# FFN stage of a slot-attention and mixture-of-experts kernel: the next group's normalized slots and first queries are turned two chunks further back in each engine's order

## The diff under test

Three numbers place the steps. Before, TensorE turned the next group's normalized slots after chunk 18 and took the first queries after chunk 21; ScalarE copied the turned slots at chunk 19 and squared them at chunk 20; the queries were turned after chunk 27. Now the turn stands after chunk 20, the copy at 21, the squares at 22, the queries after chunk 23 and their turn after chunk 29, with what hangs on those (sum of squares, scaling, casts) two chunks further back as well. GpSimd's order and VectorE's `normalize` (chunk 15) stay; on VectorE only the low part of the first queries moves.

```diff
-        QUERIES_AT, TURN_Q_AT = 5 * HC + 1, 6 * HC + 3
+        NORMED_AT, QUERIES_AT, TURN_Q_AT = 5 * HC, 5 * HC + 3, 7 * HC + 1
...
-                    if more and n == 4 * HC + 2:
+                    if more and n == NORMED_AT:
                         turn_normed(nth(i + 1, LNT_PER, RT))
                     if more and n == QUERIES_AT:
                         first_queries(i + 1)
...
                             rows_hi(i + 1, 0)
                         if e >= 1 and c == 1:
                             rows_hi(i + 1, e)
-                        if n == 4 * HC + 3:
+                        if n == NORMED_AT + 1:
                             copy_cols(hflat, gru_ps[:, 1], nth(i + 1, LNT_PER, RT))
                         if n == QUERIES_AT - 1:
```

## What the kernel has to compute

```python
def _L0_xattn_ref(slots, P, Wq, Wk, Wv, gru_wih, gru_whh, ...):
    Pn = rmsnorm(P, input_norm_w)
    k_proj, v_proj = Pn @ Wk.T, Pn @ Wv.T
    for _ in range(3):
        sn = rmsnorm(slots, slot_norm_w)
        q_proj = sn @ Wq.T
        scores = jnp.einsum('bkd,bmd->bkm', q_proj, k_proj) * SCALE
        attn = softmax(scores, axis=-2)
        attn = attn / (jnp.sum(attn, axis=-1, keepdims=True) + EPS)
        updates = jnp.einsum('bkm,bmd->bkd', attn, v_proj)
        slots = gru_cell(updates, slots, ...)
    return slots

def _L0_ffn_ref(x, router_w, w1, w2):       # 8 experts, the best 2 of each row count
    ...
    for eid in range(e):
        w = sum of the row's top-2 weights that name expert eid
        h = gelu(x_flat @ w1[eid].T)
        out = out + w[:, None] * (h @ w2[eid].T)
    return out

x = x + _L0_xattn_ref(_layernorm(x), ctx_1024, ...)
x = x + _L0_ffn_ref(_layernorm(x), router_w, w1, w2)
```

## Where the time went without the edit

| what | value |
|---|---|
| device time, median of 3 runs | 711.61 us (711.41 to 712.81) |
| the profiled execution, its own time | 711.82 us |
| its span | 710.1 us |
| busy share: TensorE, VectorE, GpSimd, ScalarE | 84%, 83%, 68%, 65% |
| chain that ended last: VectorE, TensorE, issue, GpSimd, ScalarE | 44%, 24%, 13%, 9%, 6% |
| GELU of one chunk on ScalarE, third FFN stage | 0.54 us |
| TensorE's wait in front of the turn of the first queries, third FFN stage | 0.56 us |

### One profiled run, no edit

The page is one execution under the profiler, slowest core; times in us unless marked ns, Lnnn a source line. Parts: engine busy times, 40 slices in busy tenths (PEclk is TensorE's granted clock), DMA queues, the critical chain, the costliest instruction groups (busy, mean ns, idle before and its releaser), DMA issues.

```text
span 710.1 us, 27566 instructions
## 1 busy us (share of the span) xinstructions
PE 598.8 (84%) x11916; PEld 537.3 (76%) x11916; DVE 589.3 (83%) x1310; ACT 458.1 (65%) x893; POOL 481.6 (68%) x420
## 2 busy tenths in 40 slices
PE   0476799996989799996979799996989899996897
PEld 0365799994768799995768699985768789996575
DVE  4787899997875899997874899998776899997575
ACT  2677576764867367765766367665766467764685
POOL 4343488876787488887788378886789288885221
PEclk9968999997999999997999999999899999999799
DMA  9956200003796700003696700003595400000000
GB/s 182 218 144 172 57 5 4 4 3 101 140 196 108 189 4 5 4 4 102 136 181 126 189 5 3 4 4 92 106 214 104 89 5 4 4 5 2 1 2 14
DMA packets 86852, 52.00 MB, mean 73 GB/s; under 512 B 75907, under 2 KB 80659, under 8 KB 86731
## 3 DMA queue, kind: packets, MB, share of 16 engines
q1 hardware_dynamic: 86731, 50.23, 33.0%
HBM read 30.29 MB, written 0.92 MB: 44 GB/s over the span
## 4 chain that ended last, share of the span: by engine, by line
DVE 44%; PE 24%; issue 13%; POOL 9%; ACT 6%; DMA 2%; SPq 1%; DVEq 0%; ACTq 0%; POOLq 0%
DVE score_ps L1293 8%; PE score_ps L579 6%; DVE soft L1288 5%; DVE top L1282 5%; DVE inv_sum L1340 5%; PE upd_ps L568 3%; DVE rden L1303 3%; PE score_ps L594 3%; POOL ctx_rstd L982 3%; PE score_ps L568 3%; DVE ctx_rows L1121 2%; DVE ssq L1105 2%; DMA ctx_raw<-in_ctx_dram 2%; POOL ctx_raw L986 2%; DVE score_ps L1297 2%
## 5 line engine op out<-in xcount | busy, mean ns | idle before, releaser
L1045 POOL TENSOR_TENSOR attn<-soft,attn 125x672 f16<-125x672 f32 x96 | 140.8, 1468 | 43.1 <-ACT attn L858 43.1
L1061 POOL TENSOR_TENSOR soft<-soft,rden 125x672 f32<-125x672 f32 x88 | 115.7, 1315 | 47.3 <-DVE rden L1303 47.3
L502 PE MATMUL score_ps<-qk,ctx_cols 128*128 128x56 f16 x3456 | 106.4, 188 | 9.8 <-DVE rden L1303 6.8
L579 PEld LDWEIGHTS score_ps<-w_t,hidden 128*112 128x112 f32 x768 | 98.4, 182 | 13.9 <-ACT hidden L938 4.4
L502 PEld LDWEIGHTS score_ps<-qk,ctx_cols 128*128 128x128 f16 x3456 | 97.9, 96 | 11.0 <-issue 9.6
L579 PE MATMUL score_ps<-w_t,hidden 128*112 128x128 f32 x768 | 101.0, 278 | 3.1 <-ACT hidden L938 3.1
L858 ACT CAST attn<-soft 125x672 f16<-125x672 f32 x96 | 71.2, 745 | 44.2 <-POOL soft L1061 41.9
L871 ACT ACTIVATE soft<-soft 125x672 f32<-125x672 f32 x96 | 73.0, 761 | 26.2 <-DVE soft L1288 25.9
L986 POOL TENSOR_TENSOR ctx_raw<-ctx_raw,ctx_rstd 125x1536 f32<-125x1536 f32 x24 | 67.8, 2824 | 29.0 <-DVE ctx_rstd L1117 26.4
L516 PE MATMUL upd_ps<-attn,ctx_rows 126*128 126x56 f16 x2304 | 76.5, 188 | 8.3 <-DVE h L1335 5.1
L1293 DVE TENSOR_REDUCE score_ps<-soft 125x12 f32<-125x672 f32 x96 | 81.4, 848 | 1.7 <-ACT soft L871 1.2
(11 more groups left out here) (184 smaller groups left out, 1332.0 us busy)
## 6 DMA issues: line engine op xcount, KB each, us to landing
ctx_raw<-in_ctx_dram SPq DMA_DIRECT2D x24, 672.0 KB
soft<-in_L_ffn_w_dram SPq DMA_DIRECT2D x16, 256.0 KB, 3.3
attn<-in_ctx_dram SPq DMA_DIRECT2D x4, 672.0 KB
soft<-in_ctx_dram SPq DMA_DIRECT2D x3, 672.0 KB
ctx_raw<-in_ctx_dram SPq DMA_DIRECT2D x24, 78.0 KB
x_in<-in_x_dram SPq DMA_DIRECT2D x4, 224.0 KB, 3.2
out_dram<-acc SPq DMA_DIRECT2D x4, 224.0 KB, 3.0
hidden<-in_ctx_dram SPq DMA_DIRECT2D x1, 672.0 KB
```

Source lines behind the costliest of these rows:

```text
L502: mm = pe.matmul(score_ps[:, 2 * (s % 2) + c // HALF, o:o + SLOTS], ctx_cols[:, b, cp, c, :], qk[:, g, qp, (b % GROUP) * SLOTS:(b % GROUP ...
L579: mm = pe.matmul(score_ps[0:ROWS, 2 + e % 2, t * D:(t + 1) * D], hidden32[:, n % HRING, t * ROWS:(t + 1) * ROWS], w2_t[:, e, c * D:(c + 1) ...
L1045: nc.gpsimd.tensor_tensor(attn[0:TP, s % 3, LO], soft[0:TP, s % 4], attn[0:TP, s % 3, HI], ALU.subtract).then_inc(attn_ready, 1)
L1061: nc.gpsimd.tensor_tensor(a, a, rden[0:TP, s % 2].unsqueeze(2).to_broadcast([TP, CHUNKS, SLOTS]), ALU.mult).then_inc(soft_ready, 1)
```

## Measured

Change in run time: +2.0%.

The changed kernel takes 726.19 us (median of 6 runs, 724.17 to 727.81); the kernel before took 712.04 us in 6 runs beside and ahead of it. The ratio is 1.0197, 95% interval 1.018 to 1.0215: about 14 us slower. The profiled execution took 725.55 us, with a span of 723.8 us.

A forecast was written before the change was run, and what follows sets the result against it. TensorE was taken to carry the path in the FFN stage. Per stage 2.4 + 1.6 - 0.6 = 3.4 us, over three stages 10 us, gave a forecast of 721.2 us, range 716.5 to 724.5.

The forecast's parts named there:

- GpSimd holds the cast: ScalarE, FFN stage: the cast of context rows 5 waits for GpSimd, stays put ending at 540.17, and delays copy and squares.
- The stall forecast: TensorE, before the first queries: reached near 536, squares ready at about 541.8, so a wait of five to six microseconds.
- what the gap gave: TensorE, turn of the slots: two chunks fill the gap, removing the 2.24 us stall; low clock after it estimated at 1.5 us.
- the chunk behind them: TensorE, chunk 24 after the queries: starts at about 543.5 instead of 541.12, 2.4 us late.
- the wait at the turn of the queries: TensorE, before the queries' turn: the 0.56 us wait should vanish because ScalarE is then ahead; 0.6 us gained per stage.
- the low clock behind the new stall: TensorE, after the wait for squares: low clock costs 1.5 to 2 us more per stage on the path; 1.6 summed.
- The way to a faster kernel: FFN stages: GpSimd early enough, copy not held; each wins 2.24 us stall and 1.5 us clock; about 700.5 us; faster 0.04.
- late queries are the main cost: FFN stages, experiments' rival B: late queries and their turn cost by themselves; 720 us or more with copy and squares ahead.
- The milder form: TensorE, after the new stall: the clock does not fall, kernel takes about 717 us; no separate chance given.

## Review

### Why the prediction was right and where it was wrong

**The main cause, as measured.** The change put two short ScalarE steps, the copy of the turned slots (0.5 us) and their squares (0.6 us), behind ScalarE's cast of context rows 5, which waits 4.8 us for GpSimd. TensorE, which needs the squares for the next group's first queries, stands still 5.9 us in each of three FFN stages, and its clock falls to 1.2 GHz and is slow to come back. With the copy and the squares put ahead of that cast, and all else of the change kept, the kernel took 708.99 us, 0.53% less than the kernel before; the change as made took 726.19 us, 1.97% more.

**Right: GpSimd holds the cast.** The prediction said that the cast would not move, since nothing speeds up GpSimd, and that TensorE would come to the queries near 536 and wait there. In the third stage, with the shift of the two earlier stages (9.14 us) taken off, the cast started at 538.69, against 538.70 before, TensorE stood still from 535.7 on, and the squares were ready at 550.65 - 9.14 = 541.5 us; 541.8 was forecast. The stall forecast was five to six microseconds; measured was 5.9.

**Right: what the gap gave did not last.** The old stall of 2.24 us at the turn of the slots vanished, and so did the low clock behind it. TensorE ran two chunks (2.9 us) ahead and then waited for a moment that GpSimd sets. Net, the queries started 2.1 us too late in each stage: 14.12 us later in the third, less 9.14 of shift, less 2.88 for the two chunks already done. The forecast was 2.4 for the chunk behind them.

**Right: the wait at the turn of the queries.** It was to vanish: 0.56 to 0.64 us before, none after.

**Wrong: the low clock behind the new stall.** The prediction put it at 1.5 to 2 us per stage and took 1.6. It measured 2.6, 3.6 and 3.5 us, 9.7 in all, found by keeping TensorE busy through the stall with matmuls that nothing reads: the kernel then took 715.09 us. The size is that of the old stall of 2.24 us, behind which the clock was low for only some 3.4 microseconds. But there the clock fell only about when TensorE started again, or up to some 1.2 us later; behind 5.9 us it was already down before work resumed, and it stayed down for 5.4, 7.5 and 7.2 us of the work that follows. With the measured terms the sum is 3 x (2.1 + 3.2 - 0.6) = 14.1 us, where 14.0 was measured between the traces; with 1.6 for the clock it is 9.3. This one term put the forecast of 721.2 us, and its upper bound of 724.5, too low. (Three times the predicted 3.4 us on top of 711.61 is 721.8, not 721.2; the slip is small beside the 4.8 us that the term lacked.)

The Trainium skill, "TensorE: Matmul & The Clock Gate", section "What's actually happening", says that "the default state is throttled, and activity releases the throttle". The traces agree in that the clock came back only behind renewed work, and stayed at 1.00 with matmuls in the gap. Its section "HAM oscillation — how this bites in real kernels" tells of work that starts at the lower rate behind each wait for data; here the wait is for ScalarE, and in the third stage 0.50 was already granted in the last 2.7 us of it (548.00 to 550.70).

**The rivals.** The way to a faster kernel was named as a copy that is not held, at about 700.5 us. Without the hold the kernel was faster, but by less, 708.99 us: TensorE next meets the GELU behind the same cast and waits 1.29 us for it, then 0.77 us at the turn of the queries, much as before, and 0.98 us for VectorE in front of the next scores. The waits of 1.29 and 0.98 us are what that price left out; each stage became 0.56 us shorter, not 3.7. That late queries are the main cost is refuted by the same run. The milder form, in which the clock does not fall, was put at about 717 us; with TensorE kept busy through the stall the clock did not fall, and the kernel took 715.09. GpSimd's new wait of 2.5 us per stage for the sum of squares is real but ends before anything needs its result.

**Why undoing half of it wins half.** With only the turn and the copy put back, the squares still behind the cast, the kernel took 718.92 us. In its first stage TensorE waited 1.62 us for the squares, the clock did not fall there, and the stage became 1.0 us longer; in the second and third it waited 3.2 us, the clock fell, and they became 2.7 us longer each.

### What to carry to other kernels

When a step is moved later to hide one wait, list on every engine what it now stands behind, and follow that to its slowest supplier: here a 0.5 us copy inherited a 4.8 us wait. Put short steps that the busiest engine waits for ahead of long ones that wait for a slow engine; the same change then won 0.5% instead of losing 2%. Price a stall of TensorE as its length plus the low clock behind it, and do not carry the second part over from a shorter stall: 5.9 us of waiting was followed by 2.6 to 3.6 us more.

### What the runs showed of the hardware

30 added matmuls, 5.8 us in each of three stages, made the kernel 1.5% faster (715.09 against 726.19 us). A stall of a given length does not fix its price either: behind the same 2.24 us at the turn of the slots the clock fell in all three stages of the kernel before (0.72 on average over the six microseconds behind it in each), but in the kernel with only the queries late it fell in the first stage and not in the second and third. Where it did not, TensorE merely reached the next wait sooner, waited 3.2 instead of 1.6 us, and lost the clock there. And three like stalls of 5.9 us cost 2.6, 3.6 and 3.5 us of clock. What decides between these was not tried.
